# Router columns behind the q, k, v weights, one normalisation and transposition of each row, and projected rows through DRAM

### What does this kernel compute?

```python
def reference(x, w_q, w_k, w_v, w_o, Wr, br, W1, b1, W2, b2, gamma, beta):
    xn = layernorm(x)
    return x + attn(xn, w_q, w_k, w_v, w_o) + ffn(xn, Wr, br, W1, b1, W2, b2, gamma, beta)

def attn(x, w_q, w_k, w_v, w_o):
    q, k = rope(rms_norm(heads(x @ w_q, 16))), rope(rms_norm(heads(x @ w_k, 4)))
    v = heads(x @ w_v, 4)                           # each k, v head serves 4 q heads
    s = tanh(q @ k.T / sqrt(8) / 50) * 50
    return softmax(where(causal, s, -inf)) @ v @ w_o

def ffn(x, Wr, br, W1, b1, W2, b2, gamma, beta):
    logits = x @ Wr.T + br
    w, i = top_k(logits, 2);  w = softmax(w)
    o = sum(w[j] * (relu(x @ W1[i[j]].T + b1[i[j]]) @ W2[i[j]].T + b2[i[j]]) for j in (0, 1))
    return layer_norm(x + o) * gamma + beta
```

### What was edited?

The router's 8 weight columns stand behind the 192 of q, k and v, and one matmul of 200 columns gives both results. The separate normalisation (`normalise_x`, into `xn`) and the separate router transposition and matmuls are gone; the rows that the router normalised, `xn_half`, are transposed once. As the router works ahead of attention, the projected rows of sequences 1 to 15 are stored to DRAM (`raw_store`) and loaded again one sequence ahead of their use (`raw_load`); sequence 0 stays in SBUF. v is taken in a step of its own (`v_take`). In the attention steps, rms, split and the transposes of sequence b+1 move up by about one step. The zero rows come from a smaller buffer in `w2_t3`, in 38 stores and not 18, in three portions at different places of ORDER; the copying of the expert tables in DRAM moves from the start to the end of step 2, and ScalarE no longer waits for the zero stores.

```diff
-ZERO_ROWS = 9
+ZERO_ROWS = 4
...
+EARLY_MOVES = {0: [("zero", 1)], 2: [("tables",)], 4: [("zero", 2)]}
...
-    rms = [("qk_rms", 0, k) for k in range(5)] + [("split", 0, k) for k in range(4)]
-    out = [("stats", 0), ("stats", 1), ("root", 0, 2), ("normalise_x", 0), ("x_norm", 0), ("x_norm", 1), ("stats", 2),
-           ("x_transpose", 0), ("stats", 3), ("qkv", 0, 0), ("qkv", 0, 1),
-           ("root", 2, 4)]
-    for k, part in enumerate(rms):
-        if k < 4:
-            out += [("router_transpose", k)]
-        if 1 <= k <= 4:
-            out += [("router", k - 1)]
-        out += [part]
-        if k + 2 < 4:
-            out += [("x_norm", k + 2)]
-    return out + [("k_transpose", 0)] + [("q_transpose", 0, t) for t in range(T)]
+    rms = [("v_take", 0)] + [("qk_rms", 0, k) for k in range(5)] + [("split", 0, k) for k in range(4)]
+
+    def front(c):
+        return [("x_transpose", c), ("qkv", c, 0), ("qkv", c, 1), ("raw_store", c)]
+
+    out = [("stats", 0), ("stats", 1), ("root", 0, 2), ("x_norm", 0), ("x_norm", 1), ("stats", 2)] + front(0)[:3]
+    out += [("stats", 3), ("root", 2, 4), ("x_norm", 2), ("x_norm", 3)]
+    more = front(1) + [("raw_load", 1)] + front(2) + front(3)
+    for k in range(max(len(rms), len(more))):
+        out += rms[k:k + 1] + more[k:k + 1]
+    return out + [("zero", 0), ("k_transpose", 0)] + [("q_transpose", 0, t) for t in range(T)]
...
-                at[n] += [("router_transpose", c)]
-                at[n + k % 2] += [("router", c)]
+                at[n] += [("x_transpose", c)]
+                at[n + k % 2] += [("qkv", c, 0), ("qkv", c, 1), ("raw_store", c)]
...
-    return ((("normalise_x", b + 1), s(0), s(1), "slot", s(2), "slot", ("exp", b, 0, 0),
-             ("x_transpose", b + 1), s(3), ("pv", b - 1, 3, 0), "slot", s(4), ("pv", b - 1, 3, 1), "slot", ("exp", b, 0, 1),
-             ("qkv", b + 1, 0), ("qkv", b + 1, 1), "slot"),
-            (("qk_rms", b + 1, 0), s(0), s(1), "slot", ("y_transpose", b - 1, 1), ("qk_rms", b + 1, 1), s(2), "slot",
-             ("qk_rms", b + 1, 2), ("exp", b, 1, 0), s(3), ("qk_rms", b + 1, 3), "slot", ("pv", b, 0, 0), s(4), "slot",
-             ("exp", b, 1, 1), ("qk_rms", b + 1, 4), ("pv", b, 0, 1)),
-            (("split", b + 1, 0), s(0), s(1), "slot", ("y_tok", b - 1), s(2), ("split", b + 1, 1), "slot", ("exp", b, 2, 0),
-             s(3), ("split", b + 1, 2), "slot", ("pv", b, 1, 0), s(4), "slot", ("split", b + 1, 3),
+    return ((("qk_rms", b + 1, 0), s(0), s(1), "slot", ("qk_rms", b + 1, 1), s(2), "slot", ("qk_rms", b + 1, 2), ("exp", b, 0, 0),
+             s(3), ("pv", b - 1, 3, 0), "slot", s(4), ("qk_rms", b + 1, 3), ("pv", b - 1, 3, 1), "slot", ("exp", b, 0, 1),
+             ("qk_rms", b + 1, 4), "slot"),
+            (("v_take", b + 1), s(0), s(1), "slot", ("y_transpose", b - 1, 1), ("split", b + 1, 0), s(2), "slot", ("raw_load", b + 2),
+             ("split", b + 1, 1), ("exp", b, 1, 0), s(3), ("split", b + 1, 2), "slot", ("pv", b, 0, 0), s(4), "slot",
+             ("split", b + 1, 3), ("exp", b, 1, 1), ("pv", b, 0, 1)),
+            (s(0), s(1), "slot", ("y_tok", b - 1), s(2), ("k_transpose", b + 1), "slot", ("exp", b, 2, 0),
+             s(3), ("q_transpose", b + 1, 0), "slot", ("pv", b, 1, 0), s(4), "slot", ("q_transpose", b + 1, 1),
              ("exp", b, 2, 1), ("out_proj", b - 1), ("pv", b, 1, 1), "slot"),
-            (s(0), s(1), "slot", ("k_transpose", b + 1), s(2), "slot", ("exp", b, 3, 0),
-             ("q_transpose", b + 1, 0), s(3), ("y_transpose", b, 0), ("q_transpose", b + 1, 1), "slot", ("pv", b, 2, 0),
-             ("q_transpose", b + 1, 2), s(4), "slot", ("q_transpose", b + 1, 3), ("exp", b, 3, 1), ("pv", b, 2, 1)))[g]
+            (s(0), s(1), "slot", s(2), ("q_transpose", b + 1, 2), "slot", ("exp", b, 3, 0), s(3), ("y_transpose", b, 0), "slot",
+             ("pv", b, 2, 0), ("q_transpose", b + 1, 3), s(4), "slot", ("exp", b, 3, 1), ("pv", b, 2, 1)))[g]
...
+        raw_rows = [nc.dram_tensor(f"raw_rows{c}", [P, T * QKV], f32).ap() for c in range(BATCH)]
...
-        w_qkv = sb("w_qkv", [P, QKV])
+        w_qkv = sb("w_qkv", [P, QKV + E])
         w_out = sb("w_out", [P, D])
-        wr_sb = sb("wr_sb", [P, E])
...
-        xn = sb("xn", [P, T, D])
-        xnT = sb("xnT", [P, T * P])
+        xnT = [sb(f"xnT{i}", [P, T * P]) for i in range(2)]
+        raw = [sb(f"raw{i}", [P, T, HEADS + 2 * KV, HD]) for i in range(2)]
         stats = [sb(f"stats{i}", [P, T, 6]) for i in range(2)]
-        qk = sb("qk", [P, T, HEADS + KV, HD])
+        qk_v = sb("qk_v", [P, T, HEADS + 2 * KV, HD])
+        qk, v_rows = qk_v[:, :, 0:HEADS + KV, :], qk_v[:, :, HEADS + KV:, :]
...
-        zero_rows = probs[1][:, 0:ZERO_ROWS * DW]
+        zero_rows = w2_t[W_RING - 1][:, 0:ZERO_ROWS * DW]
...
+            def raw_store(c):
+
+                sp.wait_ge(raw_landed, 2 * c + 2)
+                sp.dma_start(raw_rows[c], raw[c % 2][:, :, :, :].rearrange("p t h d -> p (t h d)")).then_inc(raw_stored[c % 2], 16)
+
+            def raw_load(c):
+
+                sp.wait_ge(raw_stored[c % 2], 16 * len(range(2 - c % 2, c + 1, 2)))
+                sp.wait_ge(rope_ready, c)
+                sp.wait_ge(v_taken, c)
+                sp.dma_start(qk_v[:, :, :, :].rearrange("p t h d -> p (t h d)"), raw_rows[c]).then_inc(raw_loaded, 16)
...
+                if n == W_RING - 1:
+                    for h in range(len(PARTS)):
+                        sp.wait_ge(zeroed[h], 16 * ZERO_DMAS[h])
...
-                if n == 1 and k == 0:
-                    for h in range(len(PARTS)):
-                        act.wait_ge(zeroed[h], 16 * ZERO_DMAS[h])
...
             def x_transpose(item):
-                pe.wait_ge(xn_ready, item[1] * T + T)
-                four_transposes(fill(pe, item), lambda t: xn[:, t, :])
+                c = item[1]
+                if PART[c] == 0:
+                    pe.wait_ge(act_xn, c + 1)
+                else:
+                    pe.wait_ge(dve_xn, (c - len(PARTS[0]) + 1) * T)
+                four_transposes(fill(pe, item), lambda t: xn_half[:, region(c) + t, 0:D])
 
             def qkv(item):
-                _, b, half = item
-                if b == 0:
+                _, c, half = item
+                if c == 0:
                     pe.wait_ge(w_ordered, KV)
-                pe.wait_ge(*freed(("x_transpose", b)))
-                bank = fill(pe, item)
+                pe.wait_ge(*freed(("x_transpose", c)))
+                bank, n = fill(pe, item), QKV + E
                 for v in range(2):
                     t = 2 * half + v
-                    last = nc.tensor.matmul(bank[:, v * QKV:(v + 1) * QKV], xnT[:, t * P:(t + 1) * P], w_qkv[:, :],
+                    last = nc.tensor.matmul(bank[:, v * n:(v + 1) * n], xnT[c % 2][:, t * P:(t + 1) * P], w_qkv[:, :],
...
-            def router_transpose(item):
-                c = item[1]
-                if PART[c] == 0:
-                    pe.wait_ge(act_xn, c + 1)
-                else:
-                    pe.wait_ge(dve_xn, (c - len(PARTS[0]) + 1) * T)
-                four_transposes(fill(pe, item), lambda t: xn_half[:, region(c) + t, 0:D])
-
-            def router(item):
-                c = item[1]
-                pe.wait_ge(*freed(("router_transpose", c)))
-                bank = fill(pe, item)
-                for t in range(T):
-                    last = nc.tensor.matmul(bank[:, t * E:(t + 1) * E], rxT[c % 2][:, t * P:(t + 1) * P], wr_sb[:, :],
-                                            start=(t == 0), stop=True, skip_group_check=True)
...
-            def normalise(b):
-
-                dve.wait_ge(ln_chain, root_done(b))
-                for t in range(T):
-                    V.tensor_scalar(xn[:, t, :], x_res[:, (b * T + t) * D:(b * T + t + 1) * D],
-                                    mv[:, b * T + t:b * T + t + 1, 0], rstd[:, b * T + t:b * T + t + 1],
-                                    ALU.subtract, ALU.mult).then_inc(xn_ready, 1)
-
             def take(item, dst):
                 bank, free = drain(dve, item)
                 V.tensor_copy(dst, bank[:, :]).then_inc(free, 1)
 
             def take_qkv(item):
-                _, b, half = item
+                _, c, half = item
+                if c == 0:
+                    dve.wait_ge(w_loaded, 16 * W_LOADS)
+                bank, free = drain(dve, item)
+                bank = bank[:, 0:2 * (QKV + E)].rearrange("p (u c) -> p u c", u=2)
+                if c >= 3:
+                    dve.wait_ge(raw_stored[c % 2], 16 * len(range(2 - c % 2, c - 1, 2)))
+                land, u0 = raw[c % 2] if c else qk_v, 2 * half
+                V.tensor_copy(land[:, u0:u0 + 2, :, :].rearrange("p u h d -> p u (h d)"), bank[:, :, 0:QKV]).then_inc(raw_landed, 1)
+                t = (c - PARTS[PART[c]][0]) * T + u0
+                V.tensor_tensor(lg_all[:, t * E:(t + 2) * E].rearrange("p (t e) -> p t e", e=E), bank[:, :, QKV:QKV + E],
```

(115 more changed lines are left out.)

### What did one profiled run look like?

The page is one execution under the profiler, slowest core; times in us unless marked ns, Lnnn a source line. Parts: engine busy times, 40 slices in busy tenths (PEclk is TensorE's granted clock), DMA queues, the critical chain, the costliest instruction groups (busy, mean ns, idle before and its releaser), DMA issues.

```text
span 944.0 us, 20686 instructions
## 1 busy us (share of the span) xinstructions
PE 767.2 (81%) x7024; PEld 531.7 (56%) x7024; DVE 707.9 (75%) x2067; ACT 758.0 (80%) x1068; POOL 470.8 (50%) x629
## 2 busy tenths in 40 slices
PE   2566589878977779998899998989999899885753
PEld 2422256656655456776676666666677676662221
DVE  6798868868557476766878789684858879779686
ACT  3378768768979678887899999989989979687890
POOL 1028843348878863443457757564434435334220
PEclk9567789889989899999999999999999999897795
DMA  6991143435555555554575757766576757660221
GB/s 169 385 293 39 40 124 94 123 87 169 155 164 166 160 146 155 153 151 128 152 214 167 233 150 222 203 183 182 156 213 202 217 175 238 182 184 9 68 67 45
DMA packets 107640, 150.17 MB, mean 159 GB/s; under 512 B 15424, under 2 KB 60608, under 8 KB 107536
## 3 DMA queue, kind: packets, MB, share of 16 engines
q1 hardware_dynamic: 98672, 130.61, 48.2%
q0 software_dynamic: 8864, 18.24, 5.4%
HBM read 115.68 MB, written 37.85 MB: 163 GB/s over the span
## 4 chain that ended last, share of the span: by engine, by line
PE 30%; DVE 19%; POOL 17%; ACT 15%; issue 10%; DMA 6%; SPq 4%; DVEq 0%; ACTq 0%; POOLq 0%
POOL rows_in L591 10%; PE ps_hid L843 7%; ACT probs L621 6%; PE ps_misc L831 6%; PE ps_y L710 5%; ACT probs L629 5%; POOL probs L568 4%; ACT hT L655 4%; PE ps_score L695 3%; POOL rows_out L599 3%; SPq L430 2%; PE ps_misc L718 2%; PE ps_misc L770 2%; PE ps_misc L825 2%; DMA rows_in<-xn_half,slot_i 2%
## 5 line engine op out<-in xcount | busy, mean ns | idle before, releaser
L621 ACT ACTIVATE probs<-ps_score 128x1024 f32<-128x1024 f32 x320 | 325.9, 1058 | 61.6 <-PE ps_score L695 56.5
L568 POOL TENSOR_SCALAR_AFFINE_SELECT probs<-probs 128x512 f32<-128x512 f32 (+1 forms) x320 | 181.7, 593 | 255.2 <-ACT probs L629 254.6
L629 ACT ACTIVATE probs<-probs 128x2048 f32<-128x2048 f32 (+1 forms) x128 | 302.9, 2366 | 1.5
L655 ACT ACTIVATE hT<-ps_hid,w_t 128x128 f32<-128x128 f32 x596 | 174.4, 402 | 81.0 <-PE ps_hid L843 80.4
L599 POOL DMA_INDIRECT rows_out<-o_row,xs x149 | 151.4, 1016 | 138.3 <-DVE o_row L1170 109.9
L710 PE MATMUL ps_y<-probs,v_aug 128*32 128x512 f32 (+3 forms) x2048 | 180.6, 474 | 34.0 <-POOL probs L568 34.0
L843 PE MATMUL ps_hid<-xsT,w_t 128*128 128x128 f32 x1192 | 167.3, 286 | 10.8 <-ACT hT L655 5.9
L831 PE MATMUL ps_misc<-w_t,hT 128*128 128x128 f32 x1192 | 166.5, 285 | 2.6 <-DVE o_row L1166 2.6
L831 PEld LDWEIGHTS ps_misc<-w_t,hT 128*128 128x128 f32 x1192 | 159.3, 206 | 3.6 <-DVE o_row L1166 3.1
L843 PEld LDWEIGHTS ps_hid<-xsT,w_t 128*128 128x128 f32 x1192 | 153.5, 201 | 13.5 <-issue 8.8
L695 PE MATMUL ps_score<-qT,kT 64*128 64x512 bf16 (+3 forms) x1024 | 119.1, 314 | 48.3 <-ACT probs L621 42.9
(11 more groups left out here) (125 smaller groups left out, 858.6 us busy)
## 6 DMA issues: line engine op xcount, KB each, us to landing
w_t<-w_b SPq DMA_DIRECT2D x149, 320.0 KB
w_t<-w_b SPq DMA_DIRECT2D x149, 258.0 KB, 2.9
rows_in<-probs SPq DMA_DIRECT2D x18, 580.5 KB, 8.2
xs<-rows_in SPq DMA_DIRECT2D x149, 64.5 KB, 2.9
space<-rows_out SPq DMA_DIRECT2D x16, 512.0 KB, 4.8
x_res<-in_x SPq DMA_DIRECT2D x16, 256.0 KB, 3.8
out<-xn_half SPq DMA_DIRECT2D x16, 256.0 KB, 2.6
rows_out<-o_row,xs POOLq DMA_INDIRECT x149
```

What stands on the lines that cost most here:

```text
L568: nc.gpsimd.affine_select(out=part, in_=part, compare_op=ALU.is_ge, fill=0.0, base=0, pattern=[[0, n] for n in part.shape[1:-1]] + [[1, P] ...
L621: nc.scalar.activation(probs[g % 2][:, k * SLOT:(k + 1) * SLOT], ps_score[(SLOTS * g + k) % 2][:, :], ACT.Tanh, scale=1.0 / (CAP * HD ** 0 ...
L629: nc.scalar.activation(v, v, ACT.Exp, scale=CAP).then_inc(exp_done, 1)
L655: last = nc.scalar.activation(hT[m % T_RING][:, c * P:(c + 1) * P], ps_hid[:, c * P:(c + 1) * P], ACT.Relu, bias=w1_t[m % W_RING][:, F + c ...
```

### How long did it take before?

| | before |
|---|---|
| median of 3 runs | 946.97 us (944.57 to 947.31) |
| the profiled execution's time, and its span | 945.75 us, 944.0 us |
| TensorE busy | 767.2 us, 81% |
| VectorE busy | 707.9 us, 75% |
| ScalarE busy | 758.0 us, 80% |
| GpSimd busy | 470.8 us, 50% |
| moved by DMA | 150.17 MB, 159 GB/s |

### What was predicted before the run?

No single engine bounds the kernel: TensorE and ScalarE share the limit from 400 to 800 us, transfers bind the opening. Gains of 6, 6 and 7 us make 19 us, from 947 to 928 us, range 908 to 944 us.

### Faster or slower?

Change in run time: +1.5%.

The kernel after takes 956.67 us (median of 4 runs, 955.93 to 962.69), beside 945.77 us for the kernel before in the same runs. The ratio is 1.0154, with a 95% interval of 1.0112 to 1.0196: it is slower, by about 1.5%. The profiled execution took 956.85 us; its span is 955.1 us. The mean granted clock of TensorE is 0.914 in it and 0.912 in that of the kernel before, so a lower clock isn't the cause.

What follows compares the result with a forecast made beforehand.

Steps and rivals of the forecast that it cites:

- What leaves the engines: Whole kernel: VectorE loses 30 us (normalisations 22, merged copies 8); TensorE's transposes and router matmuls count 25 of 50 us; ScalarE loses nothing.
- 6 us from 400 to 800 us, as half of TensorE's loss there: Attention from 400 to 800 us: half of TensorE's loss is won, 6 us, as ScalarE has only some 37 us idle.
- 6 us from the wait for the zero stores: Opening: the 12.73 us wait before ScalarE's second step goes; step 0's work then sets step 1's start, about 6 us won.
- 7 us from the earlier preparation of the next sequence: Rest of the kernel: shorter TensorE and VectorE chains and earlier preparation of the next sequence win 7 us.
- The projections' new place: From 400 us on, the moved projection leaves the steps with transposes and normalisations, 2 to 4 us of TensorE time per sequence.
- The strongest way to the other side: Tables and zero stores collide with scatters, weight loads issue late: 15 to 30 us lost over 149 slots, about 955 us; slower 0.11.

### Why was the prediction wrong?

The prediction was 928 us (908 to 944) and faster; the kernel took 956.67 us, 1.0154 of the time before. The main cause is the new order of the work. It puts parts that aren't ready, and VectorE's long rms chains, in front of work that TensorE and then ScalarE wait for, while the second normalisation and transposition, taken out of the kernel before by themselves, were worth only half a per cent. With the preparation of the next sequence put back at its old steps the ratio fell from 1.0154 to 1.0075 (1.0045 to 1.0105). With the opening's order mended and the copies of the expert tables and the last zero stores moved as well it fell to 1.0007 (0.9985 to 1.0029), and this kernel still has the merged projection and the way through DRAM.

- **What leaves the engines.** Forecast were 25 us of TensorE's time and 30 us of VectorE's; measured were 23.7 us and 31.3 us. This step held, for TensorE with some luck: kernels with the same instructions in another order read 747.0 to 752.6 us of TensorE's busy time and not 743.5 us, and 60 transposes left out of the kernel before took only 1.7 us off it. It is the busy time of two engines and says nothing of the end by itself.
- **6 us from 400 to 800 us, as half of TensorE's loss there.** This step failed. From the beginning of attention step 26 to that of step 54, about 410 to 790 us, the kernel before takes 382.7 us and the kernel after 381.5 us. The prediction took both engines for the limit because both were 89 to 92% busy over 200 us. Step by step, in the sequence looked at, ScalarE is the limit in three of four steps (12.27 us busy in a step of 12.30 us), and TensorE in the fourth (13.98 of 14.40 us), from which nothing was removed. With the preparation put back at its old steps the stretch takes 378.0 us, 4.7 us less than before, but 3.7 us of that lie in steps 26 to 28, at the end of the router's last part, and only 1.0 us in the 25 steps behind them. Taking the second normalisation and transposition out of the kernel before, and nothing else, gave 0.9948 (0.9913 to 0.9982), about 5 us in all, for 27 us of VectorE's busy time; the router's own matmuls weren't priced alone. The Trainium skill, Perfetto Trace Analysis, "Identifying the Most-Contended Engine" and "Optimization Strategy", has one improve the engine with the highest occupancy (TensorE it judges by other measures) and look for its gaps within a regime. By that, ScalarE's steps without a gap promise nothing for work taken from other engines, and the four steps of that sequence agree: 51.6 us with the removed work and 51.4 us without it.
- **6 us from the wait for the zero stores.** The wait did go (ScalarE had stood idle for 5.0 us in it), and step 0 fell from 14.5 to 9.3 us, close to what was forecast. But the opening before it grew by 4.8 us, which the prediction didn't price: the take of sequence 1's projection stood in VectorE's list in front of sequence 0's rms and waited for ScalarE, which had to normalise sequences 2 and 3 first. With one transposition moved ahead of that, the first tanh came at 43.0 us instead of 47.2 us.
- **7 us from the earlier preparation of the next sequence.** This step had the wrong sign, and it is the largest error. In step 1 TensorE waited 4.7 us for the routing behind VectorE's rms, in step 2 4.1 us for rows to transpose; steps 8 to 10 took 50.2 us, against 38.8 us before and 44.4 us with the old places alone. The most was lost in steps 29 to 37: 128.6 us, against 117.7 us before and 117.2 us with the old places. In two of these steps the transposes of k, moved up by a step, meet the adding up of the experts' results on VectorE, and TensorE waits 5.2 us in all for the copy behind it. ScalarE waits 17.4 us over the nine steps and 6.4 us with the old places. The early places do shorten the fourth steps later on: the lateness falls from 27.0 us at step 38 to 10.4 us at step 60. The sum is still a loss of about 0.8% (1.0154 against 1.0075).
- **The projections' new place.** The prediction counted them only as leaving later steps, not as coming to the router's. The kernel with all three repairs takes 945.98 us, and 940.59 us when the projections of sequences 4 to 15, with their copies and the waits between copies and stores, are left out of it; 3.5 us of the 5.4 us lie in steps 8 to 10.
- **The strongest way to the other side.** It named 955 us, near the result by luck, as its reason wasn't the cause: transfers that collide with scatters, and late weight loads. With 16 of 128 partitions of the projected rows moved, the ratio stayed at 1.0141 (1.0098 to 1.0183). TensorE's waits for expert weights did grow, from 3.9 to 8.1 us in all, by 4 us and not by 15 to 30. They were 7.7 us with the small transfers, so they don't come from the added bytes. With one transposition of the opening moved and the zero stores and tables left where they were they were 4.3 us, and in the kernel with all three repairs, as fast as the one before, still 6.4 us: they change with the order of the work and don't explain the loss. The collision is real where the order invites it: behind table copies and zero stores, one load of projected rows was 12.92 us on its way, against a median of 4.9 us for the 15 of that kernel, and VectorE waited 5.2 us for it.

Left open is how the last 0.7% (1.0075 to 1.0007) divides between the opening and the moved table copies. Only their sum with the old places was timed, though the beginnings of steps 0 to 5 put 4 us of it on the opening.

### What carries over to other kernels?

Before pricing removed work, cut the profile at the steps of the schedule and ask in each which engine has no gap. Work taken from the others in such a step is worth almost nothing, even when they are 90% busy. Then price the new order apart from the work. For each part that moves earlier, ask when its inputs are ready on that engine and who stands behind it in the same list. A long chain of small instructions moved one step forward can cost more than the work that the change saves.

### What did the runs show that had not been expected?

- Work of 27 us on VectorE, with 60 transposes on TensorE, was worth 0.5% (0.9948, 0.9913 to 0.9982) when it was left out; in the sequence looked at, three of four steps stayed at ScalarE's 12.2 to 12.3 us.
- A delay isn't carried through unchanged. The kernel after was 27.0 us late at step 38 and 10.4 us late at step 60, and of the 4.2 us won by the mended opening 1.8 us were left at step 60.
- The bytes of the round trip of projected rows through DRAM, 11.8 MB, cost nothing that could be measured in time: 1.0141 (1.0098 to 1.0183) with an eighth of them and 1.0154 (1.0112 to 1.0196) with all. The waits that come with the round trip stayed in both.
